# Score masks written by ScalarE, and x and y stored with the token shift in the address

### What does this kernel compute?

```python
def shift_tokens(t):                      # the upper 64 features come from the token before
    a, s = jnp.split(t, 2, -1)
    s = jnp.pad(s, ((0, 0), (1, 0), (0, 0)))[:, :-1]
    return jnp.concatenate([a, s], -1)

# attn_layer: 16 heads of 64, windows of 32 tokens, each looking at itself and the window before
q, k, v = jnp.split(x @ Wqkv, 3, -1)      # then l2norm, scale and rotary on q and k
mask = (it < jb) | (it > jb + w) | (jb == -1)
sim = jnp.einsum('bhwie,bhwje->bhwij', bq, bk2) * QK_SCALE
sim = jnp.where(mask, -jnp.finfo(sim.dtype).max, sim)
out = softmax(sim) @ v                    # then @ Wo

for i in range(DEPTH):                    # 6
    x = attn_layer(shift_tokens(x), ...) + x
    x = ffn_layer(shift_tokens(x), ...) + x   # layer norm, W1, a * gelu(gate), W2
```

### What does the change do?

- The mask matmuls remain for tile 0 only. From tile 1 on, one ScalarE copy (`seed`) writes the mask into banks 4 and 5 after `share` has read them, and `scores` waits for it.
- The matmuls of `weigh` set `start` only for the first head pair of each bank.
- The upper 64 partitions of `xT` and `yT` are stored one column later, so that the shifted reading is one plain slice. The writers `x_out`, `add_x` and `add_y` become two instructions of 64 partitions each; the two copies of `fetch` on ScalarE and the two subtractions on VectorE become one each; `shift` and its buffer go.
- The order of pieces is new on all four engines.

```diff
+        def shifted_half(buf, h, c, n):
+            return buf[h * DH:(h + 1) * DH, c + h:c + h + n]
...
                 def masks(T):
-                    mask = maskw[:, 0:512] if T % TILES == 0 else maskw[:, 512:1024]
                     for j in range(2):
                         take(pe, 4 + j, (exp_done, 2 * T + j + 1))
-                        nc.tensor.matmul(ps[:, 4 + j, :], identb[:, :], mask, start=True, stop=True)
+                        if T == 0:
+                            nc.tensor.matmul(ps[:, 4 + j, :], identb[:, :], maskw[:, 0:512], start=True, stop=True)
                 def scores(T, j):
                     o = T % SLOTS * P
+                    after(pe, seeded, T)
...
                             mm = nc.tensor.matmul(ps[w * WIN:(w + 1) * WIN, 4 + m // 4, (m % 4) * P:(m % 4 + 1) * P],
-                                                  pT[:, m, w * WIN:(w + 1) * WIN], vbd[:, T % 2, w, :, m, :], start=True, stop=True)
+                                                  pT[:, m, w * WIN:(w + 1) * WIN], vbd[:, T % 2, w, :, m, :], start=(m % 4 == 0), stop=True,
+                                                   skip_group_check=True)
...
                 def fetch(T):
...
-                    nc.scalar.copy(xs_hi[0:64, T % 2, :], xT[0:64, c:c + P]).then_inc(xhi_ready, 1)
-                    nc.scalar.copy(xs_hi[64:128, T % 2, :], xT[64:128, c - 1:c - 1 + P]).then_inc(xhi_ready, 1)
+                    nc.scalar.copy(xs_hi[:, T % 2, :], xT[:, c:c + P]).then_inc(xhi_ready, 1)
...
+                def seed(T):
+                    if T > 0:
+                        act.wait_ge(on_ready, T)
+                        mask = maskw[:, 0:512] if T % TILES == 0 else maskw[:, 512:1024]
+                        nc.scalar.copy(ps[:, 4:6, :], mask.rearrange("p (a c) -> p a c", a=1).broadcast_to([P, 2, 512])).then_inc(seeded, 1)
...
                 def add_x(T):
...
-                    nc.vector.tensor_tensor(yT[:, o:o + P], ps[:, 1, 0:P], xT[:, o:o + P], ALU.add).then_inc(y_done, 1)
-                def shift(f):
-                    c0, cols = chunk_cols(f)
-                    dve.wait_ge(y_done, last_tile(f) + 1)
-                    nc.vector.tensor_copy(ysh[0:64, 0:cols], yT[0:64, c0:c0 + cols]).then_inc(ysh_ready, 1)
-                    nc.vector.tensor_copy(ysh[64:128, 0:cols], yT[64:128, c0 - 1:c0 - 1 + cols]).then_inc(ysh_ready, 1)
+                    for h in range(2):
+                        nc.vector.tensor_tensor(shifted_half(yT, h, o, P), ps[h * DH:(h + 1) * DH, 1, 0:P], shifted_half(xT, h, o, P), ALU.add).then_inc(y_done, 1)
```

More of the change, by code:

```diff
@@ L69, in banks @@
             return ps[:, a:a + n, :].rearrange("p a c -> p (a c)")
-        xT = sb("xT", [P, PAD + TOKENS])
-        yT = sb("yT", [P, PAD + TOKENS])
+        xT = sb("xT", [P, PAD + TOKENS + 1])
+        yT = sb("yT", [P, PAD + TOKENS + 1])
         xnat = sb("xnat", [P, TOKENS])
@@ L118, in build @@
         rden = sb("rden", [P, 2, HEADS])
-        ysh = sb("ysh", [P, FCOLS])
+        xr = sb("xr", [P, FCOLS])
         xc = sb("xc", [P, FCOLS])
         sqc = sb("sqc", [P, FCOLS])
-        diag, xr = sqc, ysh
+        diag = sqc
         xn = sb("xn", [P, FCOLS])
@@ L176, in build @@
         identr_ready = sem("identr_ready")
+        seeded = sem("seeded")
         den_ready, rden_ready, pv_done, on_ready = (sem(n) for n in ("den_ready", "rden_ready", "pv_done", "on_ready"))
         wo_done, y_done = sem("wo_done"), sem("y_done")
-        ysh_ready, centred, xc_ready, sqc_ready = (sem(n) for n in ("ysh_ready", "centred", "xc_ready", "sqc_ready"))
+        centred, xc_ready, sqc_ready = (sem(n) for n in ("centred", "xc_ready", "sqc_ready"))
         var_done, var_ready, rstd_ready, diag_ready = (sem(n) for n in ("var_done", "var_ready", "rstd_ready", "diag_ready"))
@@ L318, in load_ff @@
         def load_ff(eng, l):
-            after(eng, x_done, NCH * l)
+            after(eng, x_done, 2 * NCH * l)
             eng.dma_start(w2[:, 0:2, :], rows("w2", l)[0:2 * P, :].rearrange("(j p) c -> p j c", p=P)).then_inc(ff_in, 16)
@@ L370, in build @@
         for bank, signal in ((0, s1_exp), (1, s1_exp), (2, s1_exp), (3, s1_exp), (4, s1_ptsb), (5, s1_ptsb), (6, s1_z), (7, s1_xtsb)):
-            bank_read[bank] = ((signal, TILES),)
+            bank_read[bank] = ((signal, 2 * TILES if signal is s1_xtsb else TILES),)
         def keys_of(qt):
@@ L434, in _ @@
                 nc.gpsimd.memset(mean_c[:, :], 1.0 / DIM).then_inc(pads, 1)
-                nc.gpsimd.memset(xT[:, 0:PAD], 0.0).then_inc(pads, 1)
-                nc.gpsimd.memset(yT[:, 0:PAD], 0.0).then_inc(pads, 1)
+                nc.gpsimd.memset(xT[:, 0:PAD + 1], 0.0).then_inc(pads, 1)
+                nc.gpsimd.memset(yT[:, 0:PAD + 1], 0.0).then_inc(pads, 1)
                 nc.gpsimd.memset(kpad[:, :, :, :], 0.0).then_inc(pads, 1)
@@ L504, in _ @@
                 for s in STEPS:
-                    at_chunk(s - 104, deviation)
-                    if s == 21:
+                    if s == 4:
+                        keep_next(TILES - 2)
+                    at_tile(s - 107, norm_q)
+                    if s == 23:
                         keep_next(TILES - 1)
-                    if s == -3:
+                    if s == -2:
                         keep(TILES - 3)
+                    at_tile(s - 107, scale_q)
+                    at_weights(s - 106, split_weights, V_PIECE)
+                    at_weights(s - 107, split_weights, K_PIECE)
                     at_chunk(s - 186, last_deviation)
[L511 to L521, removed]
+                    at_tile(s - 106, add_k)
+                    at_weights(s - 107, split_weights, Q_PIECE)
+                    at_tile(s - 106, add_q)
+                    at_weights(s - 107, split_weights, W1_PIECE)
+                    at_tile(s - 106, norm_k)
+                    at_chunk(s - 105, deviation)
             @block.tensor
@@ L564, in turn_x @@
                     pe.wait_ge(s1_xn, qt + 1)
-                    after(pe, s1_xtsb, qt)
+                    after(pe, s1_xtsb, 2 * qt)
                     nc.tensor.transpose(ps[:, 7, 0:P], xn1[:, qt % 2, :], ident[:, :]).then_inc(s1_xt, 1)
@@ L630, in project_k @@
                 def project_k(T):
-                    pe.wait_ge(xs_ready, 2 * T + 2)
+                    pe.wait_ge(xs_ready, T + 1)
                     pe.wait_ge(w_split, PIECES * (T // TILES) + K_PIECE + 1)
@@ L687, in weigh @@
                             mm = nc.tensor.matmul(ps[w * WIN:(w + 1) * WIN, 4 + m // 4, (m % 4) * P:(m % 4 + 1) * P],
-                                                  pT[:, m, w * WIN:(w + 1) * WIN], vbd[:, T % 2, w, :, m, :], start=True, stop=True)
+                                                  pT[:, m, w * WIN:(w + 1) * WIN], vbd[:, T % 2, w, :, m, :], start=(m % 4 == 0), stop=True,
+                                                   skip_group_check=True)
                     mm.then_inc(pv_done, 1)
                 def outputs(T):
-                    take(pe, 1, (y_done, T + 1))
+                    take(pe, 1, (y_done, 2 * T + 2))
                     pe.wait_ge(wo_in, 16 * (T // TILES + 1))
@@ L699, in centre @@
                 def centre(f):
-                    cols = chunk_cols(f)[1]
-                    pe.wait_ge(ysh_ready, 2 * f + 2)
+                    c0, cols = chunk_cols(f)
+                    pe.wait_ge(y_done, 2 * last_tile(f) + 2)
                     take(pe, LN_BANK, (xr_ready, f + 1))
-                    nc.tensor.matmul(ps[:, LN_BANK, 0:cols], centre_w[:, :], ysh[:, 0:cols], start=True, stop=True).then_inc(centred, 1)
+                    nc.tensor.matmul(ps[:, LN_BANK, 0:cols], centre_w[:, :], yT[:, c0:c0 + cols], start=True, stop=True).then_inc(centred, 1)
                 def variance(f):
@@ L739, in down @@
                     pe.wait_ge(hid_ready, 3 * f + 3)
-                    take(pe, DOWN_BANK, (x_done, f + 1))
+                    take(pe, DOWN_BANK, (x_done, 2 * f + 2))
                     for j, (c0, w) in enumerate(FCH):
@@ L748, in last_turn @@
                         tile, n = FF_CHUNKS[f % NCH]
-                        pe.wait_ge(x_done, f + 1)
+                        pe.wait_ge(x_done, 2 * f + 2)
                         bank = ring_bank["last", f] = 6 + len(ring_bank) % 2
@@ L757, in _ @@
                 for s in STEPS:
[L758 to L763, removed]
-                        turn_x(4)
[L765 to L768, removed]
-                        turn_x(3)
+                    if s == 52:
+                        turn_x(4)
@@ new lines, in _ @@
+                    at_chunk(s - 52, down)
+                    at_tile(s - 52, values, 0)
+                    at_chunk(s - 51, centre)
+                    at_tile(s - 53, lower, 1)
+                    at_tile(s - 52, values, 1)
+                    at_chunk(s - 51, variance)
+                    at_tile(s - 51, project_k)
+                    at_tile(s - 53, turn_p, 0)
```

(129 more changed lines are left out.)

### Where does the old version spend its time?

How to read it: one execution, slowest core, us unless ns; L and a number is a source line. 1 busy time by engine, 2 the same in 40 slices (tenths; PEclk the granted TensorE clock), 3 DMA queues, 4 the chain that set the end, 5 groups by cost and what they waited for, 6 DMA issues and landing times. The chain is left out here.

```text
span 618.6 us, 17540 instructions; the slowest of 8 cores (610.0 to 618.6 us)
## 1 busy us (share of the span) xinstructions
PE 569.6 (92%) x6675; PEld 472.6 (76%) x6675; DVE 496.0 (80%) x734; ACT 422.6 (68%) x732; POOL 459.8 (74%) x216
## 2 busy tenths in 40 slices
PE   5965899988999999999999999999999999999884
PEld 2654688867788878788878888788888788887673
DVE  0767989878898889898898888898988888988343
ACT  3624666856768768778858788867788777677531
POOL 7539998884888887897886888887987876876201
PEclk9987999997999999999999999999999999999985
DMA  8332343353333243433343443243332223221200
GB/s 232 97 86 56 101 99 91 86 114 80 91 88 99 78 116 102 120 76 100 80 117 95 109 104 88 76 121 109 90 99 71 71 68 79 63 71 45 70 2 21
DMA packets 34590, 55.09 MB, mean 89 GB/s; under 512 B 9806, under 2 KB 14156, under 8 KB 34508
## 3 DMA queue, kind: packets, MB, share of 16 engines
q1 hardware_dynamic: 31258, 50.45, 31.7%
q10 hardware_dynamic: 3250, 3.52, 2.0%
HBM read 22.14 MB, written 0.33 MB: 36 GB/s over the span
## 5 line engine op out<-in xcount | busy, mean ns | idle before, releaser
L1075 DVE TENSOR_TENSOR turn<-ps,rot 128x2048 f32<-128x2048 f32 x60 | 137.3, 2290 | 16.4 <-ACT sq L869 11.2
L472 POOL TENSOR_TENSOR rn<-ss,half 128x16 f32<-128x16 f32 x30 | 87.2, 2908 | 41.5 <-DVE ss L1105 41.3
L481 POOL TENSOR_TENSOR turn<-turn 128x1024 f32<-128x1024 f32 x30 | 72.7, 2423 | 27.0 <-DVE turn L1075 26.7
L477 POOL TENSOR_TENSOR rn<-ss,half 128x16 f32<-128x16 f32 x30 | 89.9, 2995 | 3.3 <-DVE ss L1109 3.3
L485 POOL TENSOR_TENSOR turn<-turn 128x1024 f32<-128x1024 f32 x30 | 71.4, 2379 | 19.1 <-DVE turn L1075 19.1
L892 ACT COPY kpad<-ps 64x512 f32<-64x512 f32 x120 | 69.7, 580 | 4.2 <-PE ps L601 2.0
L601 PE MATMUL ps<-ident,turn 128*128 128x128 f32 x480 | 67.8, 282 | 1.8 <-POOL turn L490 0.8
L601 PEld LDWEIGHTS ps<-ident,turn 128*128 128x128 f32 x480 | 54.9, 143 | 15.5 <-issue 7.1
L622 PE MATMUL ps<-wqk_lo,xs_hi 128*128 128x512 f32 x120 | 56.4, 470 | 7.5 <-DVE xs_lo L1057 7.5
L687 PE MATMUL ps<-vbd,pT 128*32 128x128 f32 x1920 | 60.3, 279 | 0.9 <-DVE ysh L1173 0.9
L687 PEld LDWEIGHTS ps<-vbd,pT 128*32 128x32 f32 x1920 | 52.1, 112 | 11.7 <-issue 11.7
(11 more groups left out here) (132 smaller groups left out, 1361.0 us busy)
## 6 DMA issues: line engine op xcount, KB each, us to landing
vbd<-vsb SPq DMA_DIRECT2D x480, 64.0 KB, 2.0
raw<-in_wqkv SPq DMA_DIRECT2D x18, 512.0 KB, 4.1
rot<-in_rot SPq DMA_DIRECT2D x6, 640.0 KB, 4.9
wo<-in_wo ACTq DMA_DIRECT2D x5, 512.0 KB, 3.5
raw<-in_w SPq DMA_DIRECT2D x6, 341.0 KB, 3.3
qk_sc<-in_qk_sc SPq DMA_DIRECT2D x6, 128.0 KB, 5.4
w<-in_w ACTq DMA_DIRECT2D x5, 128.0 KB
turn<-in_xT SPq DMA_DIRECT2D x1, 512.0 KB, 3.5
```

What stands on the lines that cost most here:

```text
L472: nc.gpsimd.tensor_tensor(rn[:, T % 2, 1, :], ss[:, T % 2, 1, :], half[:, :], ALU.pow).then_inc(k_norm, 1)
L477: nc.gpsimd.tensor_tensor(rn[:, T % 2, 0, :], ss[:, T % 2, 0, :], half[:, :], ALU.pow).then_inc(q_norm, 1)
L481: nc.gpsimd.tensor_tensor(by_half(t1[:, 1, :]), by_half(t1[:, 1, :]), by_half(t2[:, 1, :])[:, :, ::-1, :], ALU.add).then_inc(k_added, 1)
L1075: nc.vector.tensor_tensor(turn2[:, g, :, :].rearrange("p c (h d) -> p c h d", d=DH), src, table, ALU.mult).then_inc(done, 1)
```

### How fast was the old version?

| what | value |
|---|---|
| median of 3 runs | 620.78 us (618.42 to 621.78) |
| the profiled execution | 620.42 us |
| its span on the slowest core (core 1) | 618.6 us, granted clock 0.969 |
| spans of the other cores | 610.0 to 613.7 us |
| TensorE matmul busy | 569.6 us (92%) |
| VectorE busy | 496.0 us (80%) |
| GpSimd busy | 459.8 us (74%) |
| ScalarE busy | 422.6 us (68%) |

### Did it help?

| what | before | after |
|---|---|---|
| median | 619.97 us (4 runs) | 667.93 us (4 runs, 666.71 to 671.67) |
| spans of the cores | 610.0 to 618.6 us | 659.7 to 666.0 us |
| TensorE matmul busy, slowest core | 569.6 us (92%) | 560.7 us (84%) |
| VectorE busy | 496.0 us | 489.1 us |
| ScalarE busy | 422.6 us | 439.7 us |

The account below looks back on a forecast made before the run. The prediction took TensorE to bound the middle of the program, 98% busy from 200 to 500 us. It summed 620.8 - 12.8 - 2.4 - 2 + 4 = 607.6 and said 608.5 us, range 598 to 618 us.

Parts of the forecast that it names:

- the second term: TensorE's waits in front of the masks, 3.8 and 0.9 us in the whole run: half counted as gain, 2.4 us.
- 12.8 us less: On TensorE, the mask matmuls of 29 of the 30 tiles go, 0.44 us per tile: 12.8 us gained.
- the given-back part: Scores wait for ScalarE's mask write, 0.5 us in 12 tiles without feed-forward work before them, partly absorbed: 4 us lost.
- 2 us to the stores: Centring matmul's waits, 3.9 us, lose two shift copies; against that, residual additions become two instructions each: 2 us gained.
- The strongest way to the other side: New lists keep ScalarE late; scores wait some 0.65 us per tile, returning 19 us, ending near 623 us; slower 0.09.

### Why was the prediction wrong?

Forecast was 608.5 us, 2% faster; measured was 667.93 us, 7.7% above the 619.97 us of before.

- **The main cause is a wait that stayed when its matmuls went.** The `masks` piece still waits, in every tile, for VectorE's division that frees the score banks, although it issues nothing from tile 1 on, and the new list puts it straight behind the products with v, ahead of q's transposes. TensorE idled 58.6 us there in 29 tiles (2.2 us in one tile looked at closely, from the end of the products to 0.1 us behind the end of the division), and q's copy, q's rotation and GpSimd's additions idled behind it. With only this wait taken out and every list as changed, the kernel took 615.13 us: 52.8 us less. With only the piece put back behind q's transposes and the first up product it took 615.34 us. With the same order in the unchanged kernel that one took 656.03 us instead of 619.83. Part of the 52.8 us came by way of the clock: only in the changed kernel did TensorE's granted clock fall again and again in the middle, to 0.50 for about 3.4 us at a time, seven times on the slowest core, which made seven tiles some 1.5 us longer each, 10.4 us together. With the wait gone or moved it stayed at 1.00 there, so the drops came with the wait; no run shows why they fell in these tiles, and with the waits of 1.5 us that the same order made in the unchanged kernel there were none.
- **The step that failed** is the second term: the prediction read the waits in front of the masks (3.8 and 0.9 us) as waits that partly leave with them, and counted 2.4 us of gain. It took the wait to belong to the matmuls. It belonged to the piece, and the diff showed both the call to `take` kept for every tile and the new position, ahead of q's transposes and the first up product. The term was not a gain of 2.4 us but a loss of 53 us. Most of it was to be had from rows of the kernel before, which stand below this point. The products with v end at 309.61, the division ends at 310.97, so 1.36 us in 29 tiles is 39 us; the measured cost of the order there was 36 us. In the changed kernel the same gap is 2.1 us. By the rows and the lists that is because the second projection of q now stands ahead of k's transposes: the products with v start 0.96 us after these transposes start instead of 1.66, while the division starts 3.81 us after them instead of 3.74.

```profile
307.66 1.95 PE L687 MATMUL ps<-vbd,pT 128*32 128x128 f32 x64
...
309.74 1.23 DVE L1141 TENSOR_TENSOR on<-ps,rden 128x1024 f32<-128x1024 f32 x1 [0.18 <-PE ps L687]
```

- **Taking the masks off TensorE is a gain, but a smaller one.** 12.8 us less 4 us given back was forecast, so 8.8. With the piece behind q's transposes in both, ScalarE's writes against TensorE's matmuls made 615.3 against 621.6 us: 6.3 us, half of the 12.8 and about 70% of the 8.8. The direction of the given-back part was right: in tiles without feed-forward work the 1.05 us write lies between the division and the scores, which start 2.61 us after the division starts, against 2.68 with the matmuls. TensorE idles there instead of working.
- **The shifted stores and the new lists bring no gain.** The forecast gave 2 us to the stores. With stores and lists as changed, but the masks on TensorE and their wait behind q's transposes, the kernel took 621.62 us, a ratio of 1.0014 with an interval of 0.9991 to 1.0037. That is even only on the slowest core: over all cores of all executions of that round the median span is 617.3 us against 613.4 before, 3.9 us more. In the profiled execution of the kernel before, the slowest core (618.6 us, the others 610.0 to 613.7) is the only one whose clock fell to 0.50 between 70 and 570 us, from 139 to 146 us, and that tile took 23.8 us where the others took 18.0 to 19.3. The stores and the lists were not timed apart.
- **The strongest way to the other side was the wrong one.** It had ScalarE's write come late; the scores waited 2.6 us for it in the whole run, and the same 2.6 us in the kernel without the left-over wait, where that wait could not have hidden it.
- **A rival that fell:** VectorE's sum of k's squares stands ahead of k's rotation in the new list and looks as if it delayed the division by 1.16 us. Moved back behind the first row maximum, with the wait out of the way, the kernel was 15.5 us slower (630.84 us): the rotation waits for TensorE's transposes of k anyway, 1.27 us after they start in either order, and the sum had filled that wait.

The parts in one line: +52.8 us for the wait, -6.5 us for the masks (621.62 down to 615.13), +1.2 us for stores and lists (621.62 against 620.44 of the kernel before in the same round). These are steps of one path, so they add up to the whole, 47.5 us, by construction; that it isn't 48.0 is the difference between two medians of the kernel before (620.44 and 619.97). What carries the argument is each step by itself.

### What carries over to other kernels?

When an instruction is taken away, look for the waits that stood in its piece: on an engine that works through one list they hold up whatever comes next, and the profile books them on an instruction that has no reason to wait. If a diff moves a piece that still waits, price its new place by the gap between the instruction ahead of it and the end of what it waits for, times the number of tiles. And before an instruction is moved off the front of a wait, see whether it runs in idle time; there it is free.

### What did the runs show of the hardware?

- A ScalarE copy of a 128 x 512 bf16 mask, read twice, into two PSUM banks (1,024 f32 columns) took 1.04 to 1.05 us, as long as its square of 1,024 PSUM columns into SBUF (1.03 us).
- The products with v set `start` for the first head pair of each bank only, so that scores can add to what ScalarE wrote. The Trainium skill, "PSUM — Partial Sum Buffer", section "The four PSUM rules", says that a matmul with the first flag clears written-bits over a region, that one without it adds where the bit is set and overwrites where it is clear, and that only TensorE changes the bits; no run here isolates that rule. The flag costs no time that shows: 64 such matmuls take 1.95 us before and after.
- A wait of 2 us per tile cost less than itself: 58.6 us of idle time in front of q's transposes, of which 9.9 us come back in front of the output's transposes once the wait is gone. That is 48.7 us less idle time; with 3.8 us less busy time the span of the slowest core went from 666.0 to 613.5 us.
- TensorE's granted clock fell from 1.00 to 0.50 (1.2 GHz) for about 3.4 us at a time, four to seven times on each of the 8 cores (from 70 to 570 us), in the kernel with waits of 2.0 us per tile, and at no time between 100 and 500 us in the kernels with that wait moved or taken out, nor in the one with waits of 1.5 us per tile. In one such stretch a matmul with 256 columns started every 0.21 us instead of every 0.12. That one began at about 115.5 us, after TensorE had idled 2.2 us until 114.9. A drop cost its tile some 1.5 us.
